# Packing six of eight experts onto their chosen rows, with a DRAM round trip, in a two-layer graph kernel on one core

### What is the reference?

```python
def _L0_ffn_ref(x, Wr, W1, b1, W2, b2):       # 8 experts, D 512, hidden 256
    C = min(512, N)                           # N = 1250 here
    probs = softmax(x_flat @ Wr, axis=0)
    vals, idx = top_k(probs.T, C)             # each expert picks 512 rows
    selected = x_flat[idx]
    h = gelu(einsum('ecd,edf->ecf', selected, W1) + b1)
    out_e = einsum('ecf,efd->ecd', h, W2) + b2
    output = zeros.at[idx.reshape(-1)].add((vals[..., None] * out_e).reshape(-1, D))

def _L1_mix_ref(x, w_qkv, w_out, gamma):      # 8 heads of 64
    q, k, v = split(einsum('bnd,hd->bnh', x, w_qkv), 3)
    q = softmax(q, axis=-1) * scale; k = softmax(k, axis=-2)
    context = einsum('bhnd,bhne->bhde', k, v)
    out = einsum('bhde,bhnd->bhne', context, q)   # then w_out and a norm
```

### Which lines change?

Experts 0 and 1 stay as they were (their outputs are added at different times). For experts 2 to 7 the kernel numbers the chosen rows: VectorE makes one-hot matrices of each row's place among the 512, TensorE multiplies them (bf16) with row numbers and gate parts, and GpSimd gathers 512 normalised rows from a DRAM copy, in four indirect DMAs of 128 rows. They are transposed and go through both products with 512 columns, VectorE scales the result, and GpSimd adds it to a DRAM copy of the stream by indirect DMAs with an add. The adds of an expert wait for those of the expert before. At the end the stream is loaded back to X, and the outputs of expert 1 are added there. The staging copies and adds of the windows give way to one `tensor_reduce` of VectorE that reads PSUM. In layer 1 the values are never computed: the exponentials of the keys are multiplied with the normalised rows, and this 512x512 matrix with the value weights.

```diff
+            for t in range(T):
+                sp.wait_ge(s_xn[1], T + t + 1)
+                sp.dma_start(norm_rows[P * t:P * t + P, :], XN[:, D * t:D * t + D]).then_inc(s_xs, 16)
...
+            for t in range(T):
+                sp.wait_ge(s_oa, 2 * t + 2)
+                sp.dma_start(stream_rows[P * t:P * t + P, :], X[:, D * t:D * t + D]).then_inc(s_ys, 16)
...
+            for k in range(2):
+                sp.wait_ge(s_add[k], 16 * BL * PACKED // 2)
+            for t in range(T):
+                sp.dma_start(X[:, D * t:D * t + D], stream_rows[P * t:P * t + P, :]).then_inc(s_xr[t // 5], 16)
...
-            def add_parts(w, k):
-                st = staged[:, 960 * k:960 * k + 960].rearrange("p (s q c) -> p s q c", s=T, q=3)
-                tmp = summed[k].rearrange("p (s c) -> p s c", s=T)
-                pool.wait_ge(s_stg, w + 1)
-                pool.tensor_tensor(tmp, st[:, :, 0, :], st[:, :, 1, :], ALU.add).then_inc(s_po, 1)
-                pool.wait_ge(s_po, w + 1)
-                pool.tensor_tensor(A0v[:, :, ds(w * WIN, WIN)], tmp, st[:, :, 2, :], ALU.add).then_inc(s_stf, 1)
...
+            def gather_rows(c):
+                k = c % 2
+                pool.wait_ge(s_idx, c + 1)
+                if c >= 2:
+                    pool.wait_ge(s_gtp, BL * (c - 1))
+                for b in range(BL):
+                    pool.indirect_dma_start(XG[k][:, D * b:D * b + D], None, norm_rows,
+                                            bass.IndirectOffsetOnAxis(ap=rows[:, BL * c + b:BL * c + b + 1], axis=0)
+                                            ).then_inc(s_xg[k][b // 2], 16)
+
+            def add_rows(c):
+                k = c % 2
+                for b in range(BL):
+                    pool.wait_ge(s_yg, BL * c + b + 1)
+                    if b == 0 and c > 0:
+                        pool.wait_ge(s_add[1 - k], 16 * BL * ((c + 1) // 2))
+                    pool.indirect_dma_start(stream_rows,
+                                            bass.IndirectOffsetOnAxis(ap=rows[:, BL * c + b:BL * c + b + 1], axis=0),
+                                            yblk[BL * k + b], None, compute_op=ALU.add).then_inc(s_add[k], 16)
+
+            pool.wait_ge(s_xs, 16 * T)
+            for c in range(3):
+                gather_rows(c)
+            pool.wait_ge(s_ys, 16 * T)
+            for c in range(PACKED):
+                add_rows(c)
+                if c + 3 < PACKED:
+                    gather_rows(c + 3)
...
-                    act.activation(staged[:, 960 * k:960 * k + 960].rearrange("p (s c) -> p s c", s=T),
-                                   banks[:, :, 0:96], ACT.Copy).then_inc(s_stg, 1)
...
+            def sum_parts(w, k):
+                parts = PS[:, 1536 * k:1536 * k + NP].rearrange("p (s q c) -> p s c q", s=T, q=4)[:, :, :, 0:3]
+                v.wait_ge(s_wevac, w + 3)
+                v.tensor_reduce(A0v[:, :, ds(w * WIN, WIN)], parts, AX.X, ALU.add).then_inc(s_stf, 1)
+
+            one_hots(0)
+            one_hots(1)
+            sum_parts(0, 0)
+            with v.Fori(1, GROUP) as pair:
+                for k in range(2):
+                    one_hots(pair * 2 + k)
+                    sum_parts(pair * 2 + (k - 1), 1 - k)
...
+            def choose(c, tiles):
+                for t in tiles:
+                    n = T * c + t
+                    if n >= OHS:
+                        v.wait_ge(s_chu, n - OHS + 1)
+                    v.tensor_scalar(chosen[n % OHS], iota16[:, 0:CAP], place[:, NE * t + DENSE + c:NE * t + DENSE + c + 1],
+                                    None, ALU.is_equal).then_inc(s_ch, 1)
+
+            def number_rows(c):
+                v.wait_ge(s_chu, T * (c + 1))
+                n4 = bank(6 + c % 2, 5 * BL).rearrange("p (b q) -> p b q", q=5)
+                v.tensor_reduce(weight[:, BL * c:BL * c + BL], n4[:, :, 2:5], AX.X, ALU.add)
+                link(v.tensor_reduce(number, n4[:, :, 0:2], AX.X, ALU.add))
+                v.tensor_copy(rows[:, BL * c:BL * c + BL], number).then_inc(s_idx, 1)
+
+            def add_dense(t, b, e):
+                v.scalar_tensor_tensor(X[:, D * t:D * t + D], bank(b), gate[:, NE * t + e:NE * t + e + 1],
                                        X[:, D * t:D * t + D], ALU.mult, ALU.add).then_inc(s_oa, 1)
-                v.wait_ge(s_oa, 5 + NE * T + t + 1)
+
+            v.wait_ge(s_xs, 16 * T)
+            choose(0, range(OHS))
+            for t in range(T):
+                v.wait_ge(s_oy, 2 * t + 1)
+                v.tensor_tensor(X[:, D * t:D * t + D], bank(3), X[:, D * t:D * t + D], ALU.add).then_inc(s_oa, 1)
+                if t % 2 == 0:
+                    choose(t // 2, range(OHS, T))
+                    number_rows(t // 2)
+                    choose(t // 2 + 1, range(OHS))
+                v.wait_ge(s_oa, 2 * t + 1)
+                v.wait_ge(s_oy, 2 * t + 2)
+                add_dense(t, 4, 0)
+            choose(PACKED - 1, range(OHS, T))
+            number_rows(PACKED - 1)
+            for c in range(PACKED):
+                k = c % 2
+                if c >= 2:
+                    v.wait_ge(s_add[k], 16 * BL * (c // 2))
+                for b in range(BL):
+                    v.wait_ge(s_yc2, BL * c + b + 1)
+                    v.tensor_scalar(yblk[BL * k + b], bank(3 + b % 2), weight[:, BL * c + b:BL * c + b + 1], None,
+                                    ALU.mult).then_inc(s_yg, 1)
+            for t in range(T):
+                v.wait_ge(s_xr[t // 5], 16 * 5)
+                v.wait_ge(s_oy, 2 * T + t + 1)
+                add_dense(t, 3 + t % 2, 1)
...
+            def count_rows(c):
                 for t in range(T):
-                    pe.wait_ge(s_oa, e * T + (T + t + 1))
+                    n = T * c + t
+                    pe.wait_ge(s_ch, n + 1)
+                    for b in range(BL):
+                        last = mm(bank(6 + c % 2, 5, start=5 * b), chosen[n % OHS][:, P * b:P * b + P], token[:, t, c, :],
+                                  start=t == 0 and b == 0, stop=t == T - 1, skip_group_check=True)
+                    last.then_inc(s_chu, 1)
+
+            def dense_output(t, b, e):
+                for f in range(FB):
+                    last = mm(bank(b), hT[e][:, NP * f + P * t:NP * f + P * t + P],
+                              EW[e][:, 1024 + D * f:1024 + D * f + D], start=f == 0, stop=f == FB - 1)
+                last.then_inc(s_oy, 1)
+
+            def packed_transposes(c):
+                k = c % 2
+                for b in range(BL):
+                    pe.wait_ge(s_xg[k][b // 2], 32 * (c // 2 + 1))
+                    if BL * c + b >= 2:
+                        pe.wait_ge(s_gtc, BL * c + b - 1)
+                    for i in range(KD):
+                        last = pe.transpose(bank(b % 2, P, start=P * i), XG[k][:, D * b + P * i:D * b + P * i + P], ident[:, :])
+                    last.then_inc(s_gtp, 1)
+
+            def packed_hidden(c):
+                k = c % 2
+                pe.wait_ge(s_gtc, BL * (c + 1))
+                pe.wait_ge(s_cw[k], 48 * (c // 2 + 1))
+                for f in range(FB):
+                    if c > 0:
+                        pe.wait_ge(s_gc, FB * (c - 1) + f + 1)
+                    for i in range(KD):
+                        last = mm(bank((2, 5)[f]), CW[k][:, FF * i + P * f:FF * i + P * f + P], XGT[k][:, i, :],
+                                  start=i == 0, stop=i == KD - 1)
+                    last.then_inc(s_hc, 1)
+
+            def packed_output(c):
+                k = c % 2
+                pe.wait_ge(s_gc, FB * (c + 1))
+                for b in range(BL):
+                    if BL * c + b >= 2:
+                        pe.wait_ge(s_yg, BL * c + b - 1)
                     for f in range(FB):
-                        last = mm(bank(3 + t % 5), hT[k][:, NP * f + P * t:NP * f + P * t + P],
-                                  EW[k][:, 1024 + D * f:1024 + D * f + D], start=f == 0, stop=f == FB - 1)
-                    last.then_inc(s_oy, 1)
-
-            with pe.Fori(0, NE // 2 - 1) as pair:
-                for k in range(2):
-                    expert_output(pair * 2 + k, k, pair)
-                    hidden(pair * 2 + (k + 2), k, pair + 1)
-            for k in range(2):
-                expert_output(NE - 2 + k, k, NE // 2 - 1)
+                        last = mm(bank(3 + b % 2), hTc[k][:, CAP * f + P * b:CAP * f + P * b + P],
+                                  CW[k][:, 1024 + D * f:1024 + D * f + D], start=f == 0, stop=f == FB - 1)
+                    last.then_inc(s_yc2, 1)
+
+            pe.wait_ge(s_ro, 4)
+            pe.wait_ge(s_gelu, len(HIDDEN))
+            pe.wait_ge(s_ew2[0], 16)
+            for t in range(T):
+                if t > 0:
+                    pe.wait_ge(s_oa, 2 * t - 1)
+                mm(bank(3), prob[:, P * t:P * t + P], b2, start=True, stop=True).then_inc(s_oy, 1)
+                if t % 2 == 0:
+                    count_rows(t // 2)
+                if t > 0:
```

(149 more changed lines are left out.)

165 lines of the change are left out of this document (82 added, 83 removed).

### What does the profiler show before the change?

The page is one execution under the profiler, slowest core; times in us unless marked ns, Lnnn a source line. Parts: engine busy times, 40 slices in busy tenths (PEclk is TensorE's granted clock), DMA queues, the critical chain, the costliest instruction groups (busy, mean ns, idle before and its releaser), DMA issues.

```text
span 2032.5 us, 28785 instructions
## 1 busy us (share of the span) xinstructions
PE 1804.5 (89%) x8713; PEld 982.9 (48%) x8713; DVE 1255.9 (62%) x3246; ACT 464.1 (23%) x1047; POOL 941.4 (46%) x1160
## 2 busy tenths in 40 slices
PE   5889999998799999999999888888888888988777
PEld 3328877775344444444445444344443444434332
DVE  4439887874452121670214569879788797787854
ACT  2101111111210101110222233333333333333222
POOL 1008888885200000000000247777777777777773
PEclk8979999999689999999999989999999999989999
DMA  4000000000000100200000469999999999999995
GB/s 147 0 0 2 2 2 2 2 2 11 33 11 21 42 21 31 103 1 0 0 0 2 158 239 410 409 409 409 410 409 409 407 395 404 409 395 408 409 406 232
DMA packets 109160, 363.89 MB, mean 179 GB/s; under 512 B 12940, under 2 KB 18444, under 8 KB 109050
## 3 DMA queue, kind: packets, MB, share of 16 engines
q0 software_dynamic: 92160, 335.59, 41.7%
q1 hardware_dynamic: 16890, 26.84, 3.8%
HBM read 359.82 MB, written 2.56 MB: 178 GB/s over the span
## 4 chain that ended last, share of the span: by engine, by line
PE 59%; DVE 11%; DMA 11%; POOL 9%; issue 6%; ACT 1%; DVEq 1%; POOLq 0%; ACTq 0%
PE PS L1365 10%; PE PS L1592 8%; DMA ARENA<-in_L_ffn_w_dram,WREG 7%; PE PS L1451 7%; PE PS L1413 6%; POOL ARENA L610 6%; PE PS L1352 5%; PE PS L1485 4%; DMA XNT<-in_L_ffn_w_dram,WREG 3%; DVE ARENA L1188 3%; PE PS L1565 2%; PE PS L1287 2%; PE PS L1505 2%; PE PS L1473 2%; PE PS L1495 2%
## 5 line engine op out<-in xcount | busy, mean ns | idle before, releaser
L610 POOL DMA_INDIRECT ARENA<-in_L_ffn_w_dram,WREG x426 | 416.6, 978 | 449.8 <-DVE WREG L1163 301.0
L1592 PE MATMUL PS<-ARENA 128*128 128x512 f32 x852 | 410.3, 632 | 90.2 <-ACT ARENA L745 90.2
L745 ACT ACTIVATE ARENA<-ident,WREG 128x128 f32<-128x128 f32 x640 | 231.0, 396 | 528.5 <-DVE WREG L1192 339.4
L1188 DVE CUSTOM_DVE_ANT_0 ARENA<-ARENA 128x512 f32<-128x512 f32 x426 | 278.4, 689 | 81.4 <-DMA ARENA<-in_L_ffn_w_dram,WREG 80.8
L1592 PEld LDWEIGHTS PS<-ARENA 128*128 128x128 f32 x852 | 168.1, 203 | 310.5 <-issue 167.8
L549 POOL TENSOR_TENSOR XNT<-WREG,wparts 128x128 bf16 x400 | 221.1, 585 | 175.2 <-issue 145.8
L933 DVE TENSOR_SCALAR WREG<-iota,edgef,windows 128x1280 bf16<-128x1280 int16 x280 | 178.7, 694 | 18.2 <-PE PS L1365 17.6
L1365 PEld LDWEIGHTS PS<-XNT,WREG 128*128 128x128 bf16 x2800 | 164.7, 98 | 36.1 <-issue 32.3
L1365 PE MATMUL PS<-XNT,WREG 128*128 128x128 bf16 x2800 | 174.7, 220 | 0.0
L1018 DVE SCALAR_TENSOR_TENSOR X<-PS,WREG,X 128x512 f32<-128x512 f32 x70 | 52.5, 751 | 173.3 <-PE PS L1451 173.3
L593 POOL MEMSET ARENA<- 128x128 f32 x1 | 0.2, 209 | 332.8 <-DVEq L406 332.8
(11 more groups left out here) (320 smaller groups left out, 2266.4 us busy)
## 6 DMA issues: line engine op xcount, KB each, us to landing
WREG<-in_L_ffn_W_dram SPq DMA_DIRECT2D x16, 512.0 KB, 3.9
ARENA<-in_L_ffn_w_dram,WREG POOLq DMA_INDIRECT x426, 13.3
WREG<-in_L_mix_w_qkv_T_dram SPq DMA_DIRECT2D x1, 3072.0 KB, 10.4
X<-in_x_dram SPq DMA_DIRECT2D x1, 2560.0 KB, 10.3
out_dram<-X SPq DMA_DIRECT2D x9, 256.0 KB
WREG<-in_L_ffn_Wq_dram SPq DMA_DIRECT2D x1, 2048.0 KB, 7.7
XN<-in_L_ffn_w_dram,WREG POOLq DMA_INDIRECT x108, 13.3
XNT<-in_L_ffn_w_dram,WREG POOLq DMA_INDIRECT x106, 13.3
```

Source lines behind the costliest of these rows:

```text
L610: pool.indirect_dma_start(slot[n % SLOTS], None, d["L1_ffn_w"], bass.IndirectOffsetOnAxis(ap=rowid[k][:, g:g + 1], axis=0)).then_inc(s_gat ...
L745: act.activation(diag[g % 4], ident[:, :], ACT.Copy, scale=vals[:, g:g + 1]).then_inc(s_dg, 1)
L1188: last = v.tensor_tensor_reduce(out=down, in0=xcur[k], in1=down, scale=1.0, scalar=0.0, op0=ALU.mult, op1=ALU.add, accum_out=inner[:, g:g ...
L1592: last = mm(bank(6 + k), diag[g % 4], slot[(t * GPT + g) % SLOTS][:, D:2 * D], start=g == 0, stop=g == GPT - 1)
```

### What were the times without the change?

| what | value |
|---|---|
| time, median of 3 | 2034.65 us (2033.9 to 2035.37) |
| the profiled execution's own time | 2034.26 us |
| its span | 2032.5 us |
| TensorE busy (matmuls) | 1804.5 us, 89% |
| VectorE busy | 1255.9 us, 62% |
| ScalarE busy | 464.1 us, 23% |
| GpSimd busy | 941.4 us, 46% |
| mean granted TensorE clock | 0.948 |

### What was predicted before the run?

TensorE was taken to set the time in the expert stage and to be the limit in the windows. Experts net 104 - 20 - 20 - 5 = about 59 us off; 2034.65 - 59 + 4 - 8 = about 1972 us, range 1950 to 2000.

### What happened to the run time?

New time over old: 0.9626, so faster.

The kernel got faster: 1959.84 us median of four runs (1954.73 to 1960.96) against 2034.64 us (2033.9 to 2035.37), a ratio of 0.9626 with a 95% interval of 0.9613 to 0.9639, which is 74.8 us. The forecast was 1972 us with a range of 1950 to 2000.

A forecast was written before the change was run, and what follows sets the result against it.

The forecast's parts named there:

- Products saved by packing: Expert stage: six packed experts at about 17.1 us instead of 34.4 save 6 x 17.3 = 104 us of TensorE.
- the 16 transposes: Packed expert: 16 transposes of a quarter of the columns, estimated 3.4 us, beside 13.7 us of hidden and output matmuls.
- Numbering the rows: Phase of bias and expert 0 outputs: 240 small bf16 products and 60 one-hots make it about 20 us longer.
- The way through DRAM: After the packed experts: last add lands, 2560 KB come back, about 20 us in all with TensorE nearly idle.
- Expert 1's output: End of expert stage: output tied to VectorE's multiply-adds of 0.751 us costs a few us more, 5 in the sum.
- the forecast's slow case: Packed experts: serial indirect adds at 30 us a set make six last 180 us instead of 103, about 2049 us.
- The windows: Window stage: VectorE's added reduction fits under TensorE except in the first group, which gets longer, +4 us in all.
- The attention: Layer 1: 9.21 us of keys times values become 16 quarter products, about 3.6, and queries fill waits: -8 us.

### Why was the prediction right, and where its terms were not?

The main cause of the gain is that six experts run on 512 rows instead of 1280. The experts from their first bias product on took 256.2 us before, with TensorE busy for all of it, and 190.0 after. With the experts changed and everything else left as it was, the kernel took 1974.5 us against 2033.6, 59 of the 75 us. With the attention changed as well it took 1966.7, 7.8 us less, and with the windows too 1959.8, 6.9 us less.

- **Products saved by packing (forecast 104 us): right, and a little small.** Six dense experts took 206.1 us, six packed ones 95.8, so 110 us were saved. An expert takes 16.21 us instead of the 17.1 reckoned; the term that was too large is the 16 transposes: the outputs follow the hidden products after 2.46 us instead of 3.4.
- **Numbering the rows (forecast 20 us): mis-sized.** The phase of the biases and of expert 0's outputs went from 32.9 to 58.6 us in the profiled run, 26 us more. From the first product of expert 0 to the first packed one this run took 59.2 us; in three other kernels it was 63.2 each time: with only the experts changed, with only the old staging of the windows put back, and with every set of an expert's DRAM adds issued twice, so the numbering costs 26 to 30 us. The forecast's term names 240 small products and 60 one-hots that alternate with the adds of expert 0, and no lower clock for the products that were there already; how it comes to 20 us it does not say. That is the step that failed. The 20 output products of expert 0 took TensorE 19.51 us in the kernel before and 32.53 in the changed one, 13.0 us more for the same work:

```profile
core 0: us, PE busy (x) PEld busy (x), PEclk, DMA share, GB/s
592.15:650.74 58.59, 32.53 (x40) 10.31 (x40) 0.68 0.28 84
```

  The counting products were busy 10.4 us, and TensorE was idle for 3.0. Its granted clock was 0.68 over the phase; in the kernel before it was 0.65 during the bias products and back at 0.89 during the outputs that follow them:

```profile
594.11:607.48 13.37, 13.37 (x22) 4.98 (x21) 6.23 (x9) 0.47 (x1) 0.00 (x0) 0.65 0.00 0
607.48:626.99 19.51, 19.51 (x41) 8.58 (x42) 7.45 (x10) 0.00 (x0) 0.00 (x0) 0.89 0.00 0
```

  The kernel with the adds issued twice, through the same phase, at 0.61:

```profile
596.10:659.30 63.20, 60.28 (x276) 23.74 (x275) 29.40 (x87) 2.36 (x4) 7.93 (x8) 0.61 0.29 92
```

- **The way through DRAM (forecast 20 us): right in size, in part by luck.** From the last product of the packed experts to the first add of expert 1 it took 18.8 us. The forecast had the landing of the last add and then 10.3 us for all 2560 KB. The landing took 5.69 us, but only 6.4 us passed from the first reload to the first add, which waits for five of the ten tiles, and 5.6 us went to the three issues of adds ahead of the last one, which the forecast did not name.
- **Expert 1's output (forecast 5 us more than before): the stage took 16.9 us against 17.2.** Two of its ten tiles ran during the way through DRAM (3.60 us of TensorE); the other eight took 16.05 us, 2.0 each against 1.7 before, at a granted clock of 0.85. So the output did get dearer, by 2.5 us of TensorE, and the wait for DRAM hid it.
- **The adds as a limit (the forecast's slow case, 30 us a set): did not come.** A set takes about 11 us, under 16.2 us of TensorE. Issued twice, the sets became the limit at 24 to 26 us an expert and the kernel took 2018.4 us, so the mechanism is real, and the room is about 5 us an expert.
- **The windows (forecast 4 us longer): the wrong side.** It was argued that VectorE, busy 32.8 of 34 us in the first group of windows, would pay for the reduction. It paid 1.15 us a window, a little under the 1.2 to 1.4 reckoned, and the stage still got 4.1 us shorter (352.8 to 348.7), or 2.6 by the kernel with the DRAM adds issued twice, whose windows are those of the changed kernel (350.3):

```profile
149.29:499.55 350.26, 338.05 (x4437) 274.83 (x4437) 292.35 (x457) 17.48 (x40) 217.34 (x399) 0.99 0.01 2
```

  What held up the first windows was GpSimd, with two adds of about 1 us each between its weightings. The chain of the kernel before (line 549 weights, line 566 is the first add):

```profile
165.45 3.04 POOL XNT L549 x5
168.49 1.09 POOL WREG L566
...
174.68 3.07 POOL XNT L549 x5
```

  A window came every 9.2 us there (174.68 - 165.45), and with the adds gone a window takes 6.3 us. Up to the first product with the finished aggregate the stage took 41.0 us before and 35.6 after; VectorE was busy for all of these 35.6 us, and yet the chain runs through TensorE. From there on the stage was longer, by 1.2 us (2.7 with the adds issued twice), for a reason that was not found. With the old staging put back alone the stage took 352.7 us again. The step that failed read a high busy share of VectorE as the limit and did not follow the chain of waits through that stretch.
- **VectorE's own one-hots got shorter too.** The groups of the window stage, by shape, of the kernel before:

```profile
L933 DVE TENSOR_SCALAR WREG<-iota,edgef,windows 128x1280 bf16<-128x1280 int16 x280 | 178.7, 694 | 18.2 <-PE PS L1365 17.6
...
L933 DVE TENSOR_SCALAR XNT<-iota,edgef,windows 128x1280 bf16<-128x1280 int16 x119 | 88.4, 793 | 40.6 <-PE PS L1365 26.5 <-issue 14.1
```

  and of the changed kernel, with the reduction that is new:

```profile
L1012 DVE TENSOR_SCALAR WREG<-iota,edgef,windows 128x1280 bf16<-128x1280 int16 x279 | 167.2, 654 | 16.5 <-PE PS L1509 16.3
...
L1012 DVE TENSOR_SCALAR XNT<-iota,edgef,windows 128x1280 bf16<-128x1280 int16 x117 | 73.1, 677 | 24.1 <-PE PS L1509 14.2 <-issue 9.8
...
L1037 DVE TENSOR_REDUCE ARENA<-PS 128x960 f32 x38 | 43.7, 1150 | 0.6
```

  The one-hots took 26.8 us less in sum (267.1 to 240.3, with 399 and 396 of them in the two views; about 25 us at equal numbers), which pays for more than half of the 43.7 us of reductions; with the old staging put back they were at 691 and 790 ns again. The Trainium skill, "SBUF — State Buffer", section "Who interferes with whom", says that VectorE in a two-port mode and GpSimd lock each other out of a shared port pair for a whole instruction. By that rule fewer GpSimd adds shorten one-hots, and the trace agrees.
- **The attention (forecast 8 us): right.** The stage took 126.9 us against 134.3; measured on whole kernels the step is 7.8 us. The 9.21 us of keys times values became 3.65, and 1.7 us of VectorE behind the queries (1023.83 to 1025.51 in the kernel before), for which TensorE waited, are gone from the chain.
- **What the sum left out:** 4.2 us more ahead of the first add of a bias product, and 6.0 us less in stages that it took as unchanged (2.0 ahead of the windows, 2.2 between the experts and the attention, 1.8 behind it).

The forecast of 1972 us came within 12 us of the median because misses of both signs partly cancelled. In the profiled runs the windows (8.1 us), the products saved (6.4), expert 1's output (5.3), the way through DRAM (1.2) and the 6.0 us elsewhere came out faster than reckoned, and the numbering (5.7), the 4.2 ahead of it and the attention (0.6) slower: 16.5 us net, 79.5 saved instead of 63. That the total lay near the forecast is in that part luck; that the experts would bring most of it was the reasoned part.

Not settled: with the old staging put back the kernel was 6.9 us slower by its median, of which the window stage shows 2.4 to 4.0. The profiled run of the changed kernel was about 5 us quicker than its three other runs. Of that, about 4 us lie in the numbering phase (59.2 against 63.2 us) and 1.6 in the windows (348.7 against 350.3), as the kernel with the adds issued twice has the same code up to there. So those 4 us belong to that run and not to the staging, and 30 us for the numbering is the more usual price. Why that run kept a higher granted clock there (0.81 from 637.70 to 653.37 us, where the run with the old staging had 0.60 from 644.04 to 661.22) is not known, nor where the other 2.9 to 4.5 us of the staging's effect arise.

### What carries over to other kernels?

Work that a mask throws away is worth packing even through DRAM, when gathers, scatters and adds of one unit fit under TensorE's work for another; the price is then the numbering of the rows and one exposed round trip, here 26 to 30 and 18.8 us against 110 saved. Reckon a stretch in which TensorE alternates with another engine at the clock that such a stretch already shows, not at the full one. Before a term rests on a busy share, follow the chain of waits through that very stretch: here the engine with the highest share was not the one that held up the windows.

### What did the runs show of the hardware?

TensorE fell to its lower level while it was hardly ever idle. Busy time by stretch of the kernel with the old staging put back, through the end of the numbering phase (the columns are those of the tables by stage):

```profile
630.60:644.04 13.44, 13.12 (x55) 4.72 (x56) 5.91 (x17) 0.00 (x0) 0.00 (x0) 0.50 0.11 40
644.04:661.22 17.18, 15.31 (x106) 7.99 (x107) 7.37 (x24) 2.35 (x4) 0.00 (x0) 0.60 0.30 99
...
679.43:754.00 74.57, 71.86 (x214) 34.73 (x213) 12.76 (x17) 15.13 (x26) 39.94 (x30) 1.00 0.77 160
```

Busy 13.12 of 13.44 us by the records, and granted 0.50, which is 1.2 of 2.4 GHz; before that stretch it ran bias products with 8 rows of weights, bf16 products with five columns and single pairs of f32 products. Such a pair took 3.62 us in that stretch, and 1.91 us where the phase was at its quickest. It was back at 1.00 only in the packed experts, with f32 products back to back.

An indirect add of 128 rows of 2 KB to DRAM costs GpSimd 1.56 us against 0.98 for a gather of the same size, and lands in 5.4 us (4.6 to 6.9) against 4.3.
